# Loading the adjacency tiles of a graph network with one transfer of 128 partitions in place of two of 112 and 13

### What is the reference?

```python
# x: [3125, 128], src and dst: [53125]
def _gcn_conv(x, row, col, norm, W, b, n_nodes):      # three times, widths 32, 64, 128
    h = x @ W
    msg = h[row] * norm[:, None]
    return jax.ops.segment_sum(msg, col, num_segments=n_nodes) + b
...
x = _layernorm(x + _L0_gnn_ref(...))                   # the three convolutions
x = _layernorm(x + _L1_gnn_ref(...))                   # edge attention
# third layer
msg = feat[src] * edge_weight[:, None]
agg = jax.ops.segment_sum(msg, dst, num_segments=N)
h = _prelu(agg @ W + b, a1)                            # then batch norm, _prelu
...
x = _layernorm(x + _L3_gnn_ref(...))                   # three relations, gather and sum
```

### What was edited?

In the first 125 partitions the tile holds what it held before. The source of a tile is now 128 rows of the matrix, beginning at row 125 i, so that neighbouring tiles overlap by three rows; the destination is 128 partitions of the arena, the last three of which nobody reads. One transfer counts 16 on the semaphore, where two counted 32. The last tile reads three rows behind the matrix, in the region of unwanted values, and the clearing is made longer to cover them: FILL goes from 3015 to 3018.

```diff
-    FILL = -(-N * NE // (128 * FILLS))
-    assert N * NE + E < 2 ** 24 and FILL <= N and 128 * FILLS * FILL <= N * NE + E
+    FILL = -(-(N + 3) * NE // (128 * FILLS))
+    assert N * NE + E < 2 ** 24 and 3 * NE <= E and FILL <= N and 128 * FILLS * FILL <= N * NE + E
...
         adj_tiles = [arena[:, n * NE:(n + 1) * NE] for n in range(ABUF)]
-        adj_rows = adj_d[0:N * NE, :].rearrange("(i p c) a -> i p (c a)", p=P, c=NE)
+        adj_landing = [arena_full[:, n * NE:(n + 1) * NE] for n in range(ABUF)]
+        adj_rows = [adj_d[i * P * NE:(i * P + 128) * NE, :].rearrange("(p c) a -> p (c a)", c=NE) for i in range(NT)]
...
                     if n >= ABUF:
                         eng.wait_ge(sem("adj_used"), n - ABUF + 1)
-                    move_rows(adj_tiles[n % ABUF], adj_rows[i], sem(f"adj_landed{n % ABUF}"))
+                    eng.dma_start(adj_landing[n % ABUF], adj_rows[i]).then_inc(sem(f"adj_landed{n % ABUF}"), 16)
...
-                    pe.wait_ge(sem(f"adj_landed{n % ABUF}"), (n // ABUF + 1) * BOTH)
+                    pe.wait_ge(sem(f"adj_landed{n % ABUF}"), (n // ABUF + 1) * 16)
```

### Where does the old version spend its time?

One profiled execution on the slowest core, in us unless ns is written; L12 is line 12 of the kernel. 1 busy time (PEld: TensorE's weight loads), 2 busy tenths in 40 slices (PEclk: granted clock), 3 DMA queues, 4 the chain that ended last, 5 costly groups with the idle time before them and its releaser, 6 DMA issues. The chain is left out here.

```text
span 3355.7 us, 34153 instructions
## 1 busy us (share of the span) xinstructions
PE 1905.6 (57%) x7546; PEld 1169.8 (35%) x7546; DVE 1658.9 (49%) x4822; ACT 945.3 (28%) x2323; POOL 1770.2 (53%) x1423
## 2 busy tenths in 40 slices
PE   0024444420688878847888888867586344444441
PEld 0023333320122223325666666645233222222221
DVE  0399999910000010047999999987303233333334
ACT  0001111100000000036887777761002233333331
POOL 1377777777100000038888888861000378778775
PEclk9955555555899989978999999986798655555555
DMA  9548200000897979828999999963493344444443
GB/s 395 197 90 193 51 2 2 2 1 1 190 229 197 230 170 222 200 65 210 260 256 249 256 245 252 249 177 72 112 230 87 89 106 106 107 108 106 106 106 78
DMA packets 506446, 503.82 MB, mean 150 GB/s; under 512 B 133572, under 2 KB 475183, under 8 KB 490483
## 3 DMA queue, kind: packets, MB, share of 16 engines
q1 hardware_dynamic: 408647, 393.94, 47.3%
q0 software_dynamic: 93920, 68.19, 10.1%
q10 hardware_dynamic: 3744, 40.14, 2.8%
HBM read 339.52 MB, written 161.00 MB: 149 GB/s over the span
## 5 line engine op out<-in xcount | busy, mean ns | idle before, releaser
L288 POOL DMA_INDIRECT rows<-rel_table,idx x425 | 514.2, 1210 | 497.1 <-SPq L579 367.9
L288 POOL DMA_INDIRECT rows<-u_table,srcT x425 | 583.0, 1372 | 129.5 <-issue 123.4
L283 POOL DMA_INDIRECT adj_d<-pair_sum,place x425 | 504.4, 1187 | 139.1 <-issue 137.5
L671 PE MATMUL PS<-arena,own 125*32 125x500 f32 (+3 forms) x1050 | 430.7, 562 | 251.6 <-DMA arena<-adj_d 235.9
L705 PE MATMUL PS<-ident,rows 125*128 125x125 f32 x425 | 183.8, 470 | 379.0 <-ACT rows L929 378.4
L653 PE MATMUL PS<-ident,place_f 125*125 125x125 f32 x425 | 189.2, 445 | 350.6 <-DVE place L1279 316.8
L1451 DVE TENSOR_TENSOR tmp<-PS,dinv 125x128 f32<-125x128 f32 (+4 forms) x21 | 9.2, 436 | 707.6 <-PE PS L630 362.1
L332 POOL DMA_INDIRECT spread_v<-tmp,first_edge x25 | 31.1, 1244 | 616.3 <-DVEq L1315 609.0
L671 PEld LDWEIGHTS PS<-arena,own 125*32 125x32 f32 (+1 forms) x1050 | 121.5, 121 | 547.8 <-issue 442.6
L653 PEld LDWEIGHTS PS<-ident,place_f 125*125 125x125 f32 x425 | 136.5, 321 | 374.6 <-DVE place L1279 340.6
L1343 DVE COPY idx<-relT 125x1 int32 (+1 forms) x435 | 65.8, 154 | 370.8 <-DMA rows<-rel_table,idx 304.0
(11 more groups left out here) (260 smaller groups left out, 4295.7 us busy)
## 6 DMA issues: line engine op xcount, KB each, us to landing
arena<-adj_d SPq DMA_DIRECT2D x100, 1404.4 KB
adj_d<-xT ACTq DMA_DIRECT2D x26, 1507.5 KB, 36.3
sums<-rows_out SPq DMA_DIRECT2D x85, 336.0 KB
spread_v<-zeros SPq DMA_DIRECT2D x85, 280.0 KB
sums<-rows_out SPq DMA_DIRECT2D x85, 280.0 KB
sums<-rows_out SPq DMA_DIRECT2D x85, 224.0 KB
arena<-in_edge_attr SPq DMA_DIRECT2D x85, 192.0 KB, 5.1
arena<-spread_v SPq DMA_DIRECT2D x85, 192.0 KB, 5.1
```

The source lines that it names most:

```text
L283: eng.indirect_dma_start(out=adj_d, out_offset=bass.IndirectOffsetOnAxis(ap=place[:, t_:t_ + 1], axis=0), in_=pair_sum[:, t_:t_ + 1], in_o ...
L288: return eng.indirect_dma_start(out=dst_ap, out_offset=None, in_=tab, in_offset=bass.IndirectOffsetOnAxis(ap=index, axis=0))
L671: ins = nc.tensor.matmul(bank(c, w, b - a), h[:, i, 0:w], adj_tiles[n % ABUF][:, a:b], start=(i == 0), stop=(i == NT - 1))
```

### How long did it take before?

| what | value |
|---|---|
| time, median of three runs | 3348.35 us (3347.35 to 3351.72) |
| the profiled execution's own time | 3357.89 us |
| its span in the profile | 3355.7 us |
| mean granted TensorE clock | 0.74 |
| busy: PE, DVE, POOL, ACT | 57%, 49%, 53%, 28% of the span |
| passes 0 to 2: first and last matmul of L671 begin | 862.3 and 1423.8 us |
| pass 3: the same | 2387.0 and 2557.6 us |

### Did it help?

The kernel now needs 3.5% less time.

| | before | after |
|---|---|---|
| median of the runs | 3347.85 us (4 runs) | 3231.71 us (4 runs, 3227.30 to 3240.76) |
| ratio | | 0.9651, 95% interval 0.9629 to 0.9673 |
| span of the profiled execution | 3355.7 us | 3228.0 us |

The kernel became faster by 3.5%, 116 us between the medians and 127.7 us between the two profiled executions. What follows is read from the two traces, so it is the 127.7 us that it accounts for. The trace says where. Columns: stretch, its length, busy time of PE, PEld, DVE, ACT, POOL (instructions), granted clock, share of the DMA engines, GB/s. First before, then after.

The account below looks back on a forecast made before the run. It took each tile's load to bound the adjacency passes. Closing writes save 5 us, SyncE's single issue perhaps 0.5 us, extra traffic takes back 1 to 3 us: about 3 us less, 3345 us, range 3326 to 3363 us.

Parts of the forecast that it names:

- What sets the pace: Adjacency passes: a tile's load sets the pace; TensorE's waits in passes one to three are about 74 us real.
- How many rows each engine moves: Adjacency loads: 29 closing writes a tile mean 13 engines move eight rows, three seven; afterwards all sixteen move eight.
- The longest engine's load stays eight rows: Adjacency loads: the longest engine still moves eight rows, at 0.865 us each, and loses only one closing write.
- The saving by one closing write: Adjacency loads: the longest engine makes one closing write fewer, 0.05 us each, 5 us saved over 100 tiles.
- The slower case, one limit shared by all engines at 232 GB/s: Adjacency loads: 2.4% more bytes cost 0.166 us a tile, some 16 us, giving 3364 us; slower had 0.24.

### Why was the prediction wrong?

The prediction forecast 3345 us, a gain of 3 us, in a range of 3326 to 3363 us. The time is 3231.71 us, far outside. The main cause is that the same row of 12,840 bytes took an engine 0.57 us in the new load where it took 0.89 us in the old one, so the loads are now ahead of TensorE.

- **What sets the pace: right.** It said that TensorE waits in the adjacency passes for loads. The waits for loads, 74.2 us in passes 0 to 2 and 28.2 us in pass 3, went to 0. The rest of the 127.7 us between the traces is a first tile 3 us earlier, 12.9 us less busy time of the same matmuls (573.5 to 560.6 us), and about 8 us less in gaps between them for which the profile shows no wait (512.9 to 504.8 us).
- **How many rows each engine moves: the count stands, and it is not decisive.** It read 29 closing writes a tile (small packets, one for each engine that takes part in a transfer) as 16 for the 112 rows and 13 for the 13 rows, so thirteen engines with eight rows and three with seven, and sixteen with eight after. The trace after has 16 a tile, and so has a kernel that loads the 112 rows alone; which engines they are, no run names. But even load is not what helped: with two halves of 64 partitions, eight rows on each engine, the kernel took 3404.86 us against 3357.51 us before.
- **"The longest engine's load stays eight rows", so the time stays: this is the step that failed.** It divided the 6.92 us of a tile by eight and took the 0.865 us as what an engine needs for a row of 12,840 bytes, whatever transfer the row belongs to. That price was the one to question. A row took 0.89 us before and 0.57 us after in the same stretch, with a median of 852 and 481 ns; eight rows are then 4.6 us and not 7.1, under TensorE's own 5.6 us a tile, and TensorE sets the pace.
- **Why a row was slow: the main cause of the result.** Rows that are in flight together slow each other where they land. With nothing but transfers running, rows of this size took 0.49 us into partitions 0 to 127, 0.76 us into 0 to 111, 1.00 us into 0 to 63, and 1.77 us into 112 to 124. Eight rows took 1.77 us each into partitions 0 to 7 and 0.64 us into every ninth partition. The old load was made of two bad shapes, 0 to 111 and 112 to 124, and by itself took 0.87 us a row; the new one is the good shape. The 112 rows alone, in the kernel, still took 0.80 us a row, so most of the excess lies in them and not in the small piece.
- **The numbers fit a count of engines per landing place; this is a reading and not shown directly.** Medians of 0.481 us for all 128 partitions, 1.01 us for 0 to 63 and 1.89 us for 112 to 127 are near the ratios 1, 2 and 4, as if one, two and four engines had to share a place. The Trainium skill, SBUF — State Buffer, section on door 1, the DMA port swizzle, gives the map: sixteen ports, each with four neighbouring partitions and the four that lie 32 above, and partitions from 64 up on the other eight. The runs of a single transfer shape agree with it in all but one: by it every ninth partition would be undisturbed, and its rows took 0.64 us in the mean. For 112 and 13 rows in turn no row time was worked out from it, so their 0.87 us doesn't test it. The Trainium skill, DMA: Bandwidth & Descriptors, section on the descriptor swizzle, adds that in a transfer of 128 partitions each engine writes one port of its own; the 480 to 492 ns of nine rows in ten, with nothing else running, fit that, and no run here names the engine of a row.
- **The saving by one closing write: the term was mis-sized.** It was put at 0.05 us each and 5 us in all. A closing write took 18 ns before and 9 ns after, so one fewer on each of 100 tiles is under 2 us. With two transfers of 128 partitions and half of the columns each, the kernel took 3223.38 us, as fast as with one: the number of transfers has no part in the result.
- **The slower case, one limit shared by all engines at 232 GB/s, which would give 3364 us: wrong.** The changed kernel moves 295 GB/s in pass 0 at 82% busy, and 128-partition rows alone went at 407 GB/s. The 2.4% more bytes cost no time that shows, since the loads are ahead of TensorE.
- **A size that was there to be read.** The waits before, 102.4 us, are what quicker loads can give in waits alone; the traces then differ by 127.7 us, with the terms above on top. The prediction named 74 of the waits and then priced only the closing writes; a rival that says "the row itself may get quicker" would have had its price there.

What stays open: in the kernel, a split of 112 and 16 took 3314.04 us (one run) and 0.82 us a row, where 112 and 13 took 3357.51 us and 0.89 us a row, yet in transfers alone both took 0.87 to 0.88 us a row. How three buffers and TensorE's pace change which rows meet was not tried. One row in ten of the changed kernel still took over 0.9 us. They are mostly the first rows of a load, behind a pause of the engines: 1.0 us in the mean for the first 16 against 0.49 us for the last 96. Why a row behind a pause is slow no run shows, nor whether this is also what made the rows into every ninth partition slow, where each engine had a single row of every transfer.

### What carries over to other kernels?

When the DMA engines are busy all the time, ask what one packet of a given size takes, and whether the same packet goes quicker elsewhere in the trace or in another shape; a full share does not say that they move what they can. Here a load of 125 rows into all 128 partitions by one overlapping transfer, three useless rows included, beat two exact pieces: with nothing else running, the piece of 13 rows went at 1.77 us a row and that of 112 at 0.76 us against 0.49 us. And before pricing a change to a load, sum the waits for that load: this is what a quicker load can give in waits, here 102.4 of the 127.7 us between the traces. Other terms can come on top, so it is a size and not a ceiling.

### What did the runs show of the hardware?

- The destination partitions set the time of a row of 12,840 bytes: 0.481 us (26.7 GB/s for an engine) when all 128 partitions are in one transfer, up to 1.9 us when eight or sixteen neighbouring partitions are. Eight rows took 1.77 us each in the mean into eight neighbouring partitions and 0.64 us into every ninth.
- Halving the rows makes a row quicker in proportion: 6,420 bytes took 0.245 us in the median.
- Rows that start behind a pause of the engines are slow: 1.0 us for the first 16 of a load in the changed kernel, 0.49 us for the last 96.
- The mean granted clock of a whole run tells little of a kernel like this: 0.74 before and 0.84 after in the profiled executions, but of the four timed runs of the changed kernel the quickest, 3227.30 us, had 0.735. In the adjacency passes the granted clock was 0.95 before and 0.96 after over passes 0 to 2, and inside pass 0, from 870 to 1000 us, 0.97 before and 1.00 after. It was 1.00 there with two halves of 64 partitions too, though TensorE was busy for only 98.59 of the 130 us, so stopping for loads does not by itself show in the clock.
